# First expert tiles loaded on the rows' own counts, and the last batch reordered, in an attention and mixture-of-experts kernel

## The diff under test

Four things. ScalarE's first four row loads wait for `rows_in`, at 1 or 2: SyncE raises it to 1 when the scatters of the first 28 batches have landed, and to 2 when all rows and paddings are there. Which of the two a tile waits for (`due_i`) VectorE finds from expert 7's count after 28 batches; from the fifth tile on it is always 2. ScalarE also starts on the row table as soon as `tr_i` is written. The paddings behind each region all go through SyncE's queue, and those of the dead tiles are issued in the middle of attention. In the draining block the last batch's contexts are turned and projected earlier, the scatter of batch 25 comes after the last batch's statistics on GpSimd, and the gates of group 6 are computed one step later. A row load stands at the end of ScalarE's step and no longer at its start.

```diff
--- before.py
+++ after.py
@@ -32,7 +32,8 @@
 NPH = 2 * NB
 FILL = {0: 0, 1: 1, 3: 2, 5: 3, 7: 4}
 FILLS = len(FILL)
-SCATTER_AT = {3: 0, 4: 1, 6: 2, 7: 3}
+SCATTER_AT = {3: (0,), 4: (1,), 6: (2,), 7: (3,)}
+SCATTER_LAST = {3: (0,), 6: (1, 2), 7: (3,)}
 RB = 4
 NG, GPI, NR = NB // RB, SPI // G // RB, 22
 RING = 2 * RB
@@ -52,6 +53,8 @@
 
 SPLIT = ((0, 0), (0, 1), (1, 0))
 TABLE = 28
+ROWS_KNOWN = 21
+EARLY = NB // RB - 1
 
 
 def expert_at(place):
@@ -199,6 +202,8 @@
         changes = sb("changes", [1, NT])
         others_i = sb("others_i", [1, NT], I32)
         tr_i = sb("tr_i", [1, NT], I32)
+        full_f = sb("full_f", [1, TPI // 2])
+        due_i = sb("due_i", [1, TPI // 2], I32)
 
 
 
@@ -258,7 +263,8 @@
         route_step = sem("route_step")
         scattered = [sem(f"scattered{i}") for i in range(RING)]
         dead_in = sem("dead_in")
-        rows_placed = sem("rows_placed")
+        rows_in = sem("rows_in")
+        due_step = sem("due_step")
         table_step = sem("table_step")
         pad_in = sem("pad_in")
 
@@ -304,25 +310,26 @@
                 for loc in range(TPI):
                     step(it, loc)
 
-        def pad_regions(eng, experts):
-
-            eng.wait_ge(table_step, 1)
-            for e in experts:
-                row = eng.value_load(end_i[0:1, e:e + 1], min_val=e * REG, max_val=e * REG + TOK)
-                eng.dma_start(routed[bass.ds(row, P), :], PAD[:, :]).then_inc(pad_in, 16)
-
         def experts_sync(sp):
+
+            for i in range(RING):
+                sp.wait_ge(scattered[i], 32 * len(range(i, EARLY * RB, RING)))
+            sp.sem_inc(rows_in, 1)
+            sp.wait_ge(low_ready, 6 * NE)
+            sp.sem_inc(weights_in, 32)
+
+            sp.wait_ge(table_step, 1)
+            for e in range(NE):
+                row = sp.value_load(end_i[0:1, e:e + 1], min_val=e * REG, max_val=e * REG + TOK)
+                sp.dma_start(routed[bass.ds(row, P), :], PAD[:, :]).then_inc(pad_in, 16)
             for i in range(RING):
                 sp.wait_ge(scattered[i], 32 * NB // RING)
             sp.wait_ge(dead_in, 16 * NE)
             sp.wait_ge(pad_in, 16 * NE)
+            sp.sem_inc(rows_in, 1)
+
             sp.wait_ge(table_step, TABLE)
-            sp.wait_ge(low_ready, 6 * NE)
             sp.wait_ge(split_out, 32 * (NE - 1))
-            sp.sem_inc(rows_placed, 1)
-            sp.sem_inc(weights_in, 32)
-
-
             sp.wait_ge(xs_in[3], 16)
             for p in range(1, NE):
                 if p >= SLOTS:
@@ -375,19 +382,25 @@
             tile_blocks(pool, step)
 
         def experts_scalar(act):
-            pad_regions(act, range(NE // 2, NE))
-            act.wait_ge(rows_placed, 1)
-
-            def step(it, loc):
-
-                t = loc + 4
+            act.wait_ge(due_step, 2)
+            act.wait_ge(table_step, ROWS_KNOWN)
+
+            def load_rows(it, t):
                 if inside(it, TPI, t, NT):
+                    first = it * TPI + t if isinstance(it, int) else TPI
+                    if first < TPI // 2:
+                        due = act.value_load(due_i[0:1, first:first + 1], min_val=1, max_val=2)
+                        act.wait_ge(rows_in, due)
+                        pass_waits(act)
+                    elif first == TPI // 2:
+                        act.wait_ge(rows_in, 2)
                     if inside(it, TPI, t - TPI, NT):
                         act.wait_ge(xs_turned, it * TPI + t - TPI + 1)
                         act.wait_ge(meta_ready, it * TPI + t - TPI + 1)
                     row = act.value_load(tr_i[0:1, bass.ds(it * TPI + t, 1)], min_val=0, max_val=ROWS - P)
                     act.dma_start(XS[:, t % TPI, :], routed[bass.ds(row, P), :]).then_inc(xs_in[t % TPI], 16)
 
+            def step(it, loc):
                 t = loc + 1
                 if inside(it, TPI, t, NT):
                     act.wait_ge(xs_turned, it * TPI + t + 1)
@@ -408,6 +421,8 @@
                     if inside(it, TPI, t - 2, NT):
                         act.wait_ge(down_done, it * TPI + t)
                     act.activation(HST[0][:, t % 2, :], bank(5), ACT.Copy).then_inc(ht_high, 1)
+
+                load_rows(it, loc + 4)
 
             tile_blocks(act, step)
 
@@ -625,6 +640,12 @@
                         sp.wait_ge(s1_done, 2 * (it * PPI + 4 * ul))
                         pass_waits(sp)
                     load_delta_rows(it * (UPI * UB) + UB * (ul + 1), (ul + 1) % 2)
+
+                if s == 6 and it in (2, 3):
+                    t = (it - 2) * UPI + ul
+                    if t == 0:
+                        sp.wait_ge(pool_const, 14)
+                    sp.dma_start(routed[NE * REG + t * P:NE * REG + (t + 1) * P, :], PAD[:, :]).then_inc(dead_in, 16)
 
                 if s == 7:
                     done = (loc - 15) // 8
@@ -666,11 +687,6 @@
 
             attention_blocks(sp, step)
 
-
-            sp.wait_ge(pool_const, 14)
-            for t in range(NE):
-                sp.dma_start(routed[NE * REG + t * P:NE * REG + (t + 1) * P, :], PAD[:, :]).then_inc(dead_in, 16)
-            pad_regions(sp, range(0, NE // 2))
             experts_sync(sp)
 
         @block.gpsimd
@@ -719,8 +735,7 @@
                         pool.tensor_scalar(shift2[:, :], mv2[:, 0:1], rstd2[:, 0:1], -1.0, ALU.mult, ALU.mult
                                            ).then_inc(ln2_rstd, 1)
 
-                if w in SCATTER_AT:
-                    i = SCATTER_AT[w]
+                for i in (SCATTER_LAST if it == NIT and loc < SPI // 2 else SCATTER_AT).get(w, ()):
                     gl = (loc - 32 - w) // 16
                     if inside(it, GPI, gl, NG):
                         bl = RB * gl + i
@@ -913,6 +928,14 @@
                                           ).then_inc(on_step, 1)
 
                 routing(it, loc)
+                if it == NIT and loc == 2:
+                    dve.wait_ge(route_step, NR * (EARLY - 1) + 14)
+                    dve.tensor_scalar(full_f[:, :], t_f[:, 0:TPI // 2], float(P), float(expert_at(0) * REG + P),
+                                      ALU.mult, ALU.add).then_inc(due_step, 1)
+                    dve.wait_ge(due_step, 1)
+                    pass_waits(dve)
+                    dve.tensor_scalar(due_i[:, :], full_f[:, :], counts[0:1, expert_at(0):expert_at(0) + 1], 1.0,
+                                      ALU.is_gt, ALU.add).then_inc(due_step, 1)
 
                 if s == 3 and inside(it, UPI, ul + 1, NU):
                     dve.wait_ge(pj_filled, it * UPI * FILLS + FILLS * (ul + 1) + FILL[s] + 1)
@@ -938,9 +961,11 @@
 
             def routing(it, loc):
                 w = loc % 16
+                if it == NIT and loc in (2, 3):
+                    w = {2: 3, 3: 2}[loc]
                 if w not in (9, 12, 13, 14, 1, 2):
                     return
-                gl = (loc - (32 if w <= 2 else 16) - w) // 16
+                gl = (loc - (32 if w <= 2 else 16) - loc % 16) // 16
                 if not inside(it, GPI, gl, NG):
                     return
                 r0 = it * GPI * NR + NR * gl
@@ -1111,14 +1136,8 @@
                                        PS[:, 2:4, :].rearrange("p r t -> p (r t)"), ACT.Exp, scale=SCALE,
                                        bias=delta_col[:, bass.ds(it * BPI + (m - 1) // 2, 1)]).then_inc(probs_ready, 1)
 
-                if j == 0:
-                    bl = (loc - 8) // G
-                    if inside(it, BPI, bl, NB):
-                        act.wait_ge(ot2_done, it * BPI + bl + 1)
-                        if inside(it, BPI, bl - 1, NB):
-                            act.wait_ge(wo_done, it * BPI + bl)
-                        act.activation(ONT[0][:, :, :].rearrange("p k l -> p (k l)"), bank(7)[:, 0:KC * P], ACT.Copy
-                                       ).then_inc(ont_high, 1)
+                if j == 0 and it * BPI + (loc - 8) // G < NB - 1:
+                    contexts_rounded(it, (loc - 8) // G)
 
                 if s in (0, 1) and inside(it, UPI, ul + 1, NU):
                     act.wait_ge(pj_filled, it * UPI * FILLS + FILLS * (ul + 1) + FILL[s] + 1)
@@ -1143,6 +1162,9 @@
                         pass_waits(act)
                         act.activation(XP[:, bl % RING, 0, 0:D], X1[:, bass.ds((it * BPI + bl) * D, D)], ACT.Identity,
                                        scale=rstd2[:, 0:1], bias=shift2[:, 0:1]).then_inc(xp_ready, 1)
+
+                if j == 3 and it * BPI + (loc - 7) // G == NB - 1:
+                    contexts_rounded(it, (loc - 7) // G)
 
                 if s == 3 and inside(it, UPI, ul + 2, NU):
                     act.wait_ge(ln1_rstd, it * UPI * 3 + 3 * (ul + 3))
@@ -1187,6 +1209,14 @@
                         if inside(it, 2, n - 1, NE):
                             act.wait_ge(split_out, (it * 2 + n) * 32)
                     act.activation(split_chunk(0, i), w_raw[:, i * CHW:(i + 1) * CHW], ACT.Copy).then_inc(high_ready, 1)
+
+            def contexts_rounded(it, bl):
```

(27 more changed lines are left out.)

## The program it belongs to

```python
x = x + attention(layernorm(x), ctx, ctx, tau, delta, Wq, bq, Wk, bk, Wv, bv, Wo, bo)

def ffn(x, router_w, w_gate, w_up, w_down):
    xt = x.reshape(-1, D)                       # 4096 x 256
    topk_vals, topk_idx = jax.lax.top_k(xt @ router_w.T, 2)
    g = jax.nn.sigmoid(topk_vals)
    g = g / (g.sum(axis=-1, keepdims=True) + 1e-10)
    out = jnp.zeros_like(xt)
    for e in range(8):
        ge = jnp.sum(jnp.where(topk_idx == e, g, jnp.zeros_like(g)), axis=-1)
        h = jax.nn.silu(xt @ w_gate[e]) * (xt @ w_up[e])    # 4096 x 512
        out = out + ge[:, None] * (h @ w_down[e])
    return out.reshape(B, S, D)
x = x + ffn(layernorm(x), router_w, w_gate, w_up, w_down)
```

## Baseline

| | us |
|---|---|
| measured, median of 3 runs | 752.73 (752.26 to 753.38) |
| profiled execution | 753.47 |
| its span | 751.8 |
| TensorE busy | 682.7 (91%) |
| VectorE busy | 402.0 (53%) |
| GpSimd busy | 349.9 (47%) |
| ScalarE busy | 333.9 (44%) |

### Profiler output for the unedited kernel

How to read it: one execution, slowest core, us unless ns; L and a number is a source line. 1 busy time by engine, 2 the same in 40 slices (tenths; PEclk the granted TensorE clock), 3 DMA queues, 4 the chain that set the end, 5 groups by cost and what they waited for, 6 DMA issues and landing times.

```text
span 751.8 us, 20701 instructions
## 1 busy us (share of the span) xinstructions
PE 682.7 (91%) x6795; PEld 593.0 (79%) x6796; DVE 402.0 (53%) x962; ACT 333.9 (44%) x648; POOL 349.9 (47%) x533
## 2 busy tenths in 40 slices
PE   5999999999999999985079999999999999999994
PEld 4888888888888888864068888888888888888883
DVE  4566686767777777753524444434443444444441
ACT  3466776766676766563032322322232233223320
POOL 3244558576675757566502334243333333333333
PEclk9999999999999999998579999999999999999998
DMA  5307265463718181713676364734536463233320
GB/s 174 118 20 264 71 222 174 177 220 123 259 65 325 37 309 46 271 68 87 154 238 197 57 211 65 215 52 93 181 50 213 86 190 49 46 54 56 51 30 3
DMA packets 54284, 100.02 MB, mean 133 GB/s; under 512 B 7352, under 2 KB 44480, under 8 KB 50624
## 3 DMA queue, kind: packets, MB, share of 16 engines
q1 hardware_dynamic: 28944, 71.29, 26.7%
q0 software_dynamic: 13440, 16.86, 13.3%
q10 hardware_dynamic: 11824, 10.86, 5.4%
HBM read 53.79 MB, written 46.24 MB: 133 GB/s over the span
## 4 chain that ended last, share of the span: by engine, by line
PE 82%; issue 5%; ACT 5%; DVE 3%; POOL 2%; DMA 2%; SPq 1%; ACTq 1%; POOLq 0%; DVEq 0%
PE PS L494 27%; PE PS L520 13%; PE PS L1301 5%; PE PS L1237 5%; PE PS L509 4%; PE PS L1271 4%; PE PS L1243 3%; PE PS L1308 3%; PE PS L1256 3%; PE PS L481 2%; PE PS L1294 2%; PE PS L1319 2%; PE PS L1391 1%; PE PS L1348 1%; DVE W L937 1%
## 5 line engine op out<-in xcount | busy, mean ns | idle before, releaser
L370 POOL DMA_INDIRECT out_dram<-V,META x72 | 111.6, 1550 | 239.5 <-issue 126.6
L494 PE MATMUL PS<-W,XST_high 128*128 x576 | 187.5, 407 | 0.0
L428 DVE TENSOR_TENSOR w_raw<-PS,w_raw 128x512 f32<-128x512 f32 x72 | 49.8, 692 | 187.3 <-ACT w_raw L403 187.3
L403 ACT ACTIVATE w_raw<-PS 128x512 f32<-128x512 f32 x72 | 43.0, 597 | 173.9 <-PE PS L494 173.9
L494 PEld LDWEIGHTS PS<-W,XST_high 128*128 128x128 f32 x576 | 103.8, 190 | 20.1
L494 PE MATMUL PS<-W,XST_low 128*128 x288 | 114.1, 396 | 0.0
L520 PE MATMUL PS<-W,HST_high 128*128 x576 | 111.6, 291 | 0.8 <-DVE V L443 0.8
L1110 ACT ACTIVATE AT<-PS,delta_col 128x1024 f32<-128x1024 f32 x64 | 71.4, 1116 | 55.2 <-PE PS L1256 54.3
L520 PEld LDWEIGHTS PS<-W,HST_high 128*128 128x128 f32 x576 | 88.2, 189 | 1.2 <-issue 1.0
L885 DVE TENSOR_REDUCE NM<-PS 128x8 f32<-128x1024 f32 x64 | 78.1, 1220 | 8.7 <-PE PS L1249 6.8
L520 PE MATMUL PS<-W,HST_low 128*128 x288 | 81.2, 282 | 0.0
(11 more groups left out here) (169 smaller groups left out, 1278.1 us busy)
## 6 DMA issues: line engine op xcount, KB each, us to landing
split_weights<-W SPq DMA_DIRECT2D x14, 1536.0 KB, 7.3
W<-split_weights SPq DMA_DIRECT2D x14, 1536.0 KB, 8.7
XP<-routed_rows ACTq DMA_DIRECT2D x72, 129.0 KB, 2.5
X<-in_x_dram SPq DMA_DIRECT2D x16, 256.0 KB, 3.4
w_raw<-in_L_ffn_w_gate_dram SPq DMA_DIRECT2D x8, 512.0 KB, 9.5
w_raw<-in_L_ffn_w_up_dram SPq DMA_DIRECT2D x8, 512.0 KB, 10.5
w_raw<-in_L_ffn_w_down_dram SPq DMA_DIRECT2D x8, 512.0 KB, 8.6
out_dram<-X SPq DMA_DIRECT2D x16, 256.0 KB
```

What stands on the lines that cost most here:

```text
L370: pool.indirect_dma_start(out_by_token, bass.IndirectOffsetOnAxis(ap=META[:, t % TPI, 1:2].bitcast(U32), axis=0), YS[:, t % TPI, :], None, ...
L428: dve.tensor_tensor(HS[:, t % 2, :], bank(2 * (t % 2) + 1), SG[:, t % 2, :], ALU.mult).then_inc(h_ready, 1)
L494: ins = pe.matmul(bank(2 * (t % 2) + n), XST[a][:, t % 2, k * P:(k + 1) * P], W[:, bass.ds(w0 + (b * EW + (2 * k + n) * F), F)], start=(k ...
```

## A guess before measuring

TensorE's 18.19 us idle at the attention-to-experts handover was taken as the bound. Loads 8.6 us earlier, due reads about 0 net and perhaps 0.3 us for landing gave about 8.3 us gain: 744.5 us, range 742.9 to 746.6.

## Timing with the edit

Faster: a run takes 0.98% less time than it did.

The changed kernel takes 745.73 us (median of 4 runs, 744.5 to 746.97) against 753.06 us for the kernel before beside it: 7.3 us less, ratio 0.9902, 95% interval 0.9877 to 0.9927. The profiled execution took 744.5 us with a span of 742.7 us, 9.1 us under the span before. It was the fastest of the four executions, so the traces differ by more than the medians.

A forecast was written before the change was run, and what follows sets the result against it.

The forecast's parts named there:

- the 8.3 us forecast: Handover from attention to the experts: total gain of about 8.3 us, from ScalarE starting its row loads 8.6 us earlier.
- The row table is the last thing the first load waits for: Before the first row load: batches 24 to 27 land by about 362.6, the row table ends last, near 367.0.
- The reordered last batch brings the table 1.2 us forward: Last batch: its statistics no longer queue behind a scatter at 353.10; an estimated 1.2 us survives to the row table.
- The comparison lets the first tiles take the short wait: First expert: about ten tiles, seven eighths early, favouring the short wait; the full wait, about 753 us, is the strongest no-gain way.
- The due reads cost about nothing net: ScalarE's row loads: each due read adds about 0.3 us, only three loads precede the first rounding, about 0 net.
- Landing under other traffic may cost 0.3 us: First row loads: landing under the scatters and eight paddings still in flight may cost 0.3 us.
- The end moves one for one with the start of the expert tiles: From the start of the expert tiles TensorE is the busy engine, so the kernel's end moves one for one with it.
- Tile 4's wait for all rows gives nothing back: Tile 4's load: all rows there near 375, ScalarE reaches it after the first silu, near 377, so nothing is lost.
- The tiles behind the handover run as before: Expert tiles after the handover: an unstated assumption; the forecast's sum has no term for a change in their time.

## Looking back

### Why the prediction's number was right, and which of its steps were not

The predicted range of 742.9 to 746.6 us (centre 744.5) held the measured 745.73 us, and the direction was right. That the number held is luck, because two errors cancelled: the handover from attention to the expert tiles gave less than the 8.3 us forecast, and 2.7 us came from something that was not in the sum at all, the place of two small tiles in SBUF. With the handover changed but those two tiles not allocated, the kernel took 748.82 us, outside the range; so would 5.7 us less than the 753.06 us measured here.

The main cause of the gain is what was named: the first four tiles' row loads no longer wait for the last scatter and the paddings. With that wait alone put back into the changed kernel it took 751.76 us against 745.73, so the early loads are worth 6.0 us there. The whole handover is worth less than that, because the change also pays for reading the due value (which says how many rows a tile has to wait for) and for paddings that land later: 4.7 us in the traces, 5.7 us by the times without the two tiles (748.82 against 754.51), about 4.0 us by the ratios with them on both sides (0.9902 and 0.9955). The steps of the forecast in turn:

- *The row table is the last thing the first load waits for.* Right. With the change the loads follow the table directly, 1.9 us after it is begun (366.58 to 368.53), and TensorE's wait falls from 18.19 to 13.25 us.
- *The reordered last batch brings the table 1.2 us forward.* Right in kind, mis-sized: 0.8 us, counted from attention's last output copy. With the old order put back alone the kernel took 746.26 us.
- *The comparison lets the first tiles take the short wait.* Right: the first loads went out at 368.53 and 370.55 us, before the last scatter was even issued (371.07).
- *The due reads cost about nothing net.* This step failed. They make the loads 2.0 us apart instead of 1.1 and put the first 0.7 us later. With the reads taken out the first expert matmul came 1.3 us sooner in the trace (7.5 instead of 8.8 us after the start of the table); the kernel took 745.25 us, which its runs do not tell from 745.73.
- *Landing under other traffic may cost 0.3 us.* This step failed too, and it is the larger miss. The first load took 3.3 us to its use instead of 2.3, and the second 4.4 instead of at most 2.2; the forecast priced the first tile's rows and overlooked that TensorE turns the second tile's rows ahead of the first tile's matmuls. For the second load, which the chain runs through, the traffic that does it is the paddings: with them held back and the scatters still in flight it took 2.3 us. This agrees with the Trainium skill, DMA: Bandwidth & Descriptors, section "Queues, rings and completion order": each DMA engine serves the queues that have work in turn, so rows asked for on ScalarE's queue share the engines with paddings on SyncE's. What slows the first load is not settled: it took 2.8 us to its use with the paddings held back.
- *The end moves one for one with the start of the expert tiles.* It did not at first: of 7.1 us at the issue of the first load, 6.1 were left at the first turn of rows, 5.2 at the first gate matmul and 4.7 at the third tile, where the granted clock comes back to 2.4 GHz only at 379.2 us, 4 us after the matmuls began; the kernel before began them at 381.2 and had it back at 383.9. The last 0.5 us go with the clock: in the eight traces in which ScalarE does not stand at the wait for all rows, the third tile is rounded 5.4 us after the first gate matmul where the full clock came back 2.7 us after it, 5.8 to 6.0 where it took 3.5 to 3.9, 6.3 where it took 4.7, and 6.6 where it took 5.3 to 5.8. One of the traces with 6.6 is that of the kernel before with only two unused tiles added, in which the first gate matmul starts as in the kernel before, 36.35 us after attention's last output copy.
- *Tile 4's wait for all rows gives nothing back.* Right: tile 4's load went out at 380.87, right behind the first silu, with no wait in ScalarE's timeline. With the paddings held back until the second tile's rows had landed, ScalarE stood 5 us there and the kernel took 750.25 us.
- *The tiles behind the handover run as before.* This was taken for granted, and it failed. A steady tile takes 4.833 us instead of 4.869, and the 69 tiles 2.7 us less in all. The cause is the allocation of the change's two small helper tiles in SBUF. Added unused to the kernel before they give 750.66 us against 754.01 (ratio 0.9955, interval 0.9935 to 0.9976) and the same 4.833; the change with its helpers in old tiles goes back to 4.869 and takes 748.82 us, 5.7 us under the kernel before beside it.

So in the traces the gain of 9.1 us in span is 4.7 from the handover up to the third tile, 2.7 from the two tiles, and 1.7 at the two ends of the span that no step accounts for. Of that, 0.6 us lie ahead of the change, where attention's last output copy started anywhere from 343.5 to 346.6 us in the nine traces of this study. The last 1.1 us lie behind the last tile's rounding, a stretch that took between 22.8 and 24.2 us in them; why is open.

### What to carry to other kernels

When a wait is split so that the first tiles may go early, price the landing of every load that the first result needs in the engine's own order, with all transfers that are now in flight beside it, and move transfers that nobody needs yet (here the paddings) behind them only as far as the next full wait allows; no place for them that pays was found here. And check the stretches that a change does not touch: compare the steady period before and after, and if it moved, add the change's allocations alone, unused, to the old kernel before crediting the idea with the gain.

### What the runs showed of the hardware that was not expected

- Two unused SBUF tiles of 4 elements on one partition made a kernel whose instructions are the same 0.45% faster (0.24 to 0.65%). At the full clock the expert matmuls take 2 to 3 ns less each with the tiles (W with the low part of the hidden values 279 ns instead of 282), those of attention take the same (289 ns on W, 400 on QB and Kt). Of the operands only XST and HST, which hold the rows and hidden values of an expert tile, are allocated behind the two tiles in the source, W ahead of them; that their address is what matters is argued from this, not shown.
- The second row load, of 129 KB, landed in at most 2.2 us beside other row loads alone and in 2.33 us beside indirect scatters, and in 3.9 to 4.8 us beside scatters and paddings of its own size from another queue (five traces).
- The stretch at the lower clock around the handover was not the same in every kernel: 349.7 to 383.9 in the kernel before, 345.1 to 379.2 in the change, and 346.8 to 387.8 with the full wait put back. Runs of the changed kernel at a mean granted clock of 0.974 and 0.976 took 744.5 and 744.6 us, those at 0.970 and 0.971 took 747.0 and 746.8, so part of the spread between runs goes with the clock.
